# One exponential and a TensorE transpose in the second graph network, and layer 0's norm weight and shift moved to ScalarE in both

### What does this kernel compute?

```python
# network 0, per layer: three products with W, scores, masked exp, normalised; then
h = relu(_layer_norm(ctx, ln_a[l], ln_b[l]))          # (z - mu) / (sigma + eps) * a + b
# network 1, per layer
u = jnp.einsum('bid,bjd->bij', h, h) / temper          # symmetric in i and j
a = jax.nn.softmax(u, axis=-1)
delta = a * adjacency_matrix
attn = delta / (jnp.sum(delta, axis=-1, keepdims=True) + 1e-10)
hl, hs, hr = h @ wl.T + b_l, h @ ws.T + b_s, h @ wr.T + b_r
ctx = (attn * upper) @ hl + diag(attn)[..., None] * hs + (attn * lower) @ hr
h = relu((ctx - mean) / sqrt(var + 1e-12) * g + beta)
```

### What was edited?

In the second network the scores are computed as one symmetric 128x128 product per tile, with all three terms, into one bank. One exponential per tile takes the row maximum as its bias and gives the row sums too; TensorE transposes the result into the other score bank, and the masks read it from there. In both networks layer 0's norm weight and shift are no longer applied by VectorE along the rows. ScalarE scales the rows by the reciprocal deviation (in the second network it subtracts the mean too), TensorE transposes, and ScalarE applies weight, shift and relu to the transposed tile, where they are one value per partition: once to an fp32 tile `F`, once to the rounded high part. The low part is `F` minus the high part.

```diff
 # both networks, ScalarE split_t (network 0 shown)
-act.activation(HT[g][0][:, c, :], bank[...][:, :], ACT.Relu if l else ACT.Copy).then_inc(ht_hi, 1)
+if l == 0:
+    act.activation(HT[g][0][:, c, :], ps, ACT.Copy).then_inc(ht_hi, 1)
+else:
+    act.wait_ge(drained, jobs.drained(("T", l, 1 - g, c), it if g == 1 else it - 1))
+    act.activation(F[:, c, :], ps, ACT.Relu, scale=gain_t[:, c:c + 1], bias=beta_t[:, c:c + 1])
+    act.activation(HT[g][0][:, c, :], ps, ACT.Relu, scale=gain_t[:, c:c + 1], bias=beta_t[:, c:c + 1]).then_inc(ht_hi, 1)
 # both, VectorE split_t, l == 1
-dve.scalar_tensor_tensor(lo, ps[:, :], 0.0, hi, ALU.max, ALU.subtract).then_inc(drained, 1)
+dve.tensor_tensor(lo, F[:, c, :], hi, ALU.subtract).then_inc(drained, 1)
 # both, ScalarE, in instances 1 and 2 of a step, behind the split of the first row tile
+def scale_rows(it, g):
+    act.wait_ge(fc_ready, n + 1)                      # network 1: mb_ready
+    for t in range(GT):                               # network 1: ACT.Identity, bias=MB[:, t:t + 1]
+        ins = act.activation(O[g][:, t, :], O[g][:, t, :], ACT.Copy, scale=FC[:, t:t + 1])
+    ins.then_inc(o_ready, 1)
 # network 0, VectorE statistics, l == 0
-dve.scalar_tensor_tensor(O[g][:, t, :], ps[t][:, 0:D], MV[:, t, 0:1], gain[:, l, :], ALU.subtract, ALU.mult)
+dve.tensor_scalar(O[g][:, t, :], ps[t][:, 0:D], MV[:, t, 0:1], None, ALU.subtract)
 # both, VectorE finish, l == 0
-    ins = dve.scalar_tensor_tensor(O[g][:, t, :], O[g][:, t, :], FC[:, t:t + 1], beta[:, l, :], ALU.mult, ALU.add)
 # network 1, VectorE statistics
+if l == 0:
+    return
 for t in range(GT):
     ins = dve.scalar_tensor_tensor(O[g][:, t, :], O[g][:, t, :], MV[:, t, 0:1], gain[:, l, :], ALU.subtract, ALU.mult)
 # network 1, VectorE finish, l == 0
+dve.scalar_tensor_tensor(MB[:, :], MV[:, :, 0], -1.0, FC[:, :], ALU.mult, ALU.mult).then_inc(mb_ready, 1)
 # network 1, TensorE
-def score_parts(it, l, g):   # 2 x 128x512 cross, 12 x 128x256
-    ...
-def scores(it, l, g):        # adds the copied high-by-low part and its transpose
-    ...
-def shift(it, l, g):         # adds the row maxima's shift matrix
-    ...
+def scores(it, l, g):
+    pe.wait_ge(z_done, it * INST + (l * PAIR + g + 1))
+    pe.matmul(ubank[0][:, :], lhsT=identr[:, :], rhs=flat(cross[:, :, :]), start=True, stop=True)
+    for c in range(KC):
+        pe.wait_ge(drained, jobs.drained(("T", l, g, c), it - (l == 0 and g == 0)))
+        for t in range(GT):
+            cols = slice(t * P, (t + 1) * P)
+            for j, (a, b) in enumerate(TERMS):
+                last = pe.matmul(scores_in[:, t, :], lhsT=HT[g][:, a, c, cols], rhs=HT[g][:, b, c, cols], ...)
+    last.then_inc(u_full, 1)
+def turn(it, l, g):          # where shift stood
+    pe.wait_ge(z_done, n + 2)
+    pe.wait_ge(em_done, n + 1)
+    for t in range(GT):
+        last = pe.transpose(turned[:, t, :], E[:, t, :], ident[:, :])
+    last.then_inc(et_full, 1)
 # network 1, order on TensorE
-    score_parts(*ahead)
-combine(it, l, g, range(0, 1))
-    scores(*ahead)
-combine(it, l, g, range(1, GT))
+    scores(*ahead)
+combine(it, l, g, range(GT))
 # network 1, ScalarE: copy_hlo and the second exps are gone, the first becomes exps
-    ins = act.activation(E[:, b * BT:(b + 1) * BT, :], score(b), ACT.Exp, scale=TEMPER)
 # network 1, VectorE maxima
-dve.tensor_scalar(NM[:, :], MX[:, :], -1.0, None, ALU.mult).then_inc(nm_done, 1)
-dve.tensor_scalar(NT[:, :], as_f32(NM[:, :]), TEMPER, None, ALU.mult).then_inc(bias_ready, 1)
-for t in range(GT):
-    ins = dve.tensor_scalar(SH[:, t, :], ident[:, :], as_f32(NM[:, t:t + 1]), None, ALU.mult)
+dve.tensor_scalar(NT[:, :], MX[:, :], -TEMPER, None, ALU.mult).then_inc(bias_ready, 1)
 # network 1, VectorE mask_exp
-    ins = dve.tensor_tensor(EM[:, side], E[:, :, :], AM[g][:, side], ALU.mult)
+    ins = dve.tensor_tensor(EM[:, side], turned, AM[g][:, side], ALU.mult)
```

More of the change, by code:

```diff
@@ L162, in network0 @@
         bias, gain, beta = (sb(n, [P, LAYERS, D]) for n in ("bias", "gain", "beta"))
+        gain_t, beta_t = sb("gain_t", [P, KC]), sb("beta_t", [P, KC])
+        F = sb("f", [P, KC, GT * P])
         AT = [sb(f"at{g}", [P, GT, P]) for g in range(PAIR)]
@@ L192, in network0 @@
             sem(n) for n in ("var_ready", "sd_ready", "o_ready", "var2_ready", "rs_ready", "nb_ready", "o_out"))
+        fc_ready = sem("fc_ready")
         v_done = sem("v_done")
@@ L239, in _ @@
                     sp.dma_start(dst[:, l], src[l].partition_broadcast(P)).then_inc(c_in, 16)
+            for dst, src in ((gain_t, ln_a), (beta_t, ln_b)):
+                sp.dma_start(dst[:, :], src[0].rearrange("(c p) -> p c", p=P), allow_slow_non_contiguous=True).then_inc(c_in, 16)
             load(0, 1, first=True)
@@ L442, in body @@
                     split_h(it, l, g, 0)
+                    if k in (1, PAIR):
+                        scale_rows(it, k - 1)
                     exps(it, l, g)
@@ L468, in _ @@
                 split_weight(m)
+            act.wait_ge(c_in, 16 * (3 * LAYERS + 2))
             body(0, first=True)
@@ L579, in network0 @@
         V_FINISH, V_RESIDUAL = 2, 4 * GT - 1
-        V_STEPS = INST * (3 * GT - 1 + V_FINISH) + PAIR * V_RESIDUAL
+        V_STEPS = INST * (3 * GT - 1) + PAIR * (V_FINISH - 1) + PAIR * V_FINISH + PAIR * V_RESIDUAL
         @block.vector
@@ L688, in statistics @@
                             own(it, a[t])
-                        dve.scalar_tensor_tensor(O[g][:, t, :], ps[t][:, 0:D], MV[:, t, 0:1], gain[:, l, :],
-                                                 ALU.subtract, ALU.mult).then_inc(drained, 1)
+                        if l == 0:
+                            dve.tensor_scalar(O[g][:, t, :], ps[t][:, 0:D], MV[:, t, 0:1], None, ALU.subtract).then_inc(drained, 1)
+                        else:
+                            dve.scalar_tensor_tensor(O[g][:, t, :], ps[t][:, 0:D], MV[:, t, 0:1], gain[:, l, :],
+                                                     ALU.subtract, ALU.mult).then_inc(drained, 1)
             def finish(now, it, l, g):
                 dve.wait_ge(sd_ready, it * INST + (l * PAIR + g + 1))
+                if l == 0 and g == 1:
+                    dve.wait_ge(o_ready, it * PAIR + 1)
+                elif l == 1 and g == 0:
+                    dve.wait_ge(o_ready, it * PAIR + 2)
                 own(now, step(dve.scalar_tensor_tensor(FC[:, :], SD[:, :], float(np.sqrt(D / (D - 1.0))), WS[:, :], ALU.mult, ALU.add)))
+                dve.wait_ge(drained, jobs.drained(("C", l, g, GT - 1), it))
+                if l < LAYERS - 1:
+                    dve.reciprocal(FC[:, :], FC[:, :]).then_inc(fc_ready, 1)
+                    return
                 own(now, step(dve.reciprocal(FC[:, :], FC[:, :])))
-                dve.wait_ge(drained, jobs.drained(("C", l, g, GT - 1), it))
                 s = {}
                 for t in range(GT):
-                    ins = dve.scalar_tensor_tensor(O[g][:, t, :], O[g][:, t, :], FC[:, t:t + 1], beta[:, l, :], ALU.mult, ALU.add)
[L702 to L706, removed]
+                    s[t] = step(dve.scalar_tensor_tensor(O[g][:, t, :], O[g][:, t, :], FC[:, t:t + 1], beta[:, l, :], ALU.mult, ALU.add))
                 for t in range(GT):
@@ L783, in _ @@
                 split_weight(m)
-            dve.wait_ge(c_in, 16 * 3 * LAYERS)
+            dve.wait_ge(c_in, 16 * (3 * LAYERS + 2))
             body(0, first=True)
@@ L834, in network1 @@
         ident, W, X, O, A, bank, ubank = core.ident, core.W, core.X, core.O, core.A, core.bank, core.ubank
-        identr, ones = sb("identr", [P, P], F32R), sb("ones", [P, P], F32R)
-        cross = sb("cross", [P, BT, 2, P], F32R)
+        identr = sb("identr", [P, P], F32R)
+        cross = sb("cross", [P, GT, P], F32R)
         bias = sb("bias", [P, LAYERS, 3, D])
         gain, beta = (sb(n, [P, LAYERS, D]) for n in ("gain", "beta"))
+        gain_t, beta_t = sb("gain_t", [P, KC]), sb("beta_t", [P, KC])
+        F = sb("f", [P, KC, GT * P])
+        MB = sb("mb", [P, GT])
         AT = sb("at", [P, GT, P])
@@ L864, in network1 @@
         x_free, a_free, stored = ([sem(f"{n}{g}") for g in range(PAIR)] for n in ("x_free", "a_free", "stored"))
[L865 to L868, removed]
+        ht_hi, u_full, z_done, et_full = (sem(n) for n in ("ht_hi", "u_full", "z_done", "et_full"))
+        em_done, es_done, dg_done, p_hi, p_lo = (
+            sem(n) for n in ("em_done", "es_done", "dg_done", "p_hi", "p_lo"))
         hl_hi, hl_lo = sem("hl_hi"), sem("hl_lo")
@@ L871, in network1 @@
             sem(n) for n in ("var_ready", "sd_ready", "o_ready", "var2_ready", "rs_ready", "nb_ready", "o_out"))
-        mx_done, nm_done, bias_ready, den_done = (sem(n) for n in ("mx_done", "nm_done", "bias_ready", "den_done"))
+        mx_done, bias_ready, den_done = (sem(n) for n in ("mx_done", "bias_ready", "den_done"))
+        mb_ready = sem("mb_ready")
         v_done = sem("v_done")
@@ L875, in network1 @@
```

(84 more changed lines are left out.)

23 lines of the change are left out of this document (10 added, 13 removed).

### Where does the old version spend its time?

The page is one execution under the profiler, slowest core; times in us unless marked ns, Lnnn a source line. Parts: engine busy times, 40 slices in busy tenths (PEclk is TensorE's granted clock), DMA queues, the critical chain, the costliest instruction groups (busy, mean ns, idle before and its releaser), DMA issues.

```text
span 1920.0 us, 32356 instructions
## 1 busy us (share of the span) xinstructions
PE 1788.2 (93%) x10312; PEld 1677.2 (87%) x10312; DVE 1500.3 (78%) x3468; ACT 659.2 (34%) x1470; POOL 800.2 (42%) x867
## 2 busy tenths in 40 slices
PE   7999999999999999999699998998989989899994
PEld 6989889898998988898699898998989989899994
DVE  4676766767576676767689989898899988999987
ACT  4233333333333333333433333333323333243332
POOL 2234423433433333443245444554444545455553
PEclk9999999999999999999899999999999999999997
DMA  5010010101101010111300101001010010110100
GB/s 189 1 53 19 17 55 0 53 19 38 34 17 55 0 53 19 36 34 33 108 1 17 55 0 53 19 17 55 0 41 31 17 54 2 36 36 17 53 1 33
DMA packets 58405, 65.76 MB, mean 34 GB/s; under 512 B 18880, under 2 KB 58304, under 8 KB 58304
## 3 DMA queue, kind: packets, MB, share of 16 engines
q1 hardware_dynamic: 58304, 64.76, 10.9%
HBM read 39.58 MB, written 25.17 MB: 34 GB/s over the span
## 4 chain that ended last, share of the span: by engine, by line
PE 24%; DVE 17%; issue 8%; POOL 1%; DVEq 1%; ACT 1%; POOLq 0%; ACTq 0%
PE core_bank L988 15%; PE core_bank L1000 3%; DVE core_o L1312 3%; DVE core_o L1323 2%; DVE core_o L1297 2%; PE core_bank L943 2%; DVE n_st L1301 2%; PE core_u L959 2%; DVE n_hb L1271 2%; DVE n_hs L1271 1%; DVE n_em L1280 1%; DVE n_sh L1259 1%; DVE n_st L1344 1%; PE core_u L955 1%; DVE n_mx L1252 1%
## 5 line engine op out<-in xcount | busy, mean ns | idle before, releaser
L988 PE MATMUL core_bank<-core_w,n_ht 128*128 128x384 f32 x3456 | 637.5, 340 | 53.3 <-DVE n_hs L1271 43.8
L988 PEld LDWEIGHTS core_bank<-core_w,n_ht 128*128 128x128 f32 x3456 | 605.9, 191 | 64.6 <-DVE n_hs L1271 51.1
L306 PE MATMUL core_bank<-n_ht,core_w 128*128 128x512 f32 x1728 | 402.7, 390 | 0.7 <-DVE n_ht L639 0.7
L306 PEld LDWEIGHTS core_bank<-n_ht,core_w 128*128 128x128 f32 x1728 | 323.1, 188 | 66.3 <-DVE n_ht L639 1.1
L1147 POOL TENSOR_TENSOR n_hl<-n_hb,n_hl 128x384 fp32r<-128x384 f32 x256 | 264.8, 1055 | 178.4 <-ACT n_hl L1072 176.2
L1072 ACT ACTIVATE n_hl<-n_hb 128x384 fp32r<-128x384 f32 x256 | 127.3, 523 | 387.8 <-DVE n_hb L1271 387.8
L646 DVE TENSOR_TENSOR n_n<-core_bank,n_n 128x512 fp32r<-128x512 f32 x192 | 128.1, 688 | 148.9 <-ACT n_n L412 131.3
L529 POOL TENSOR_TENSOR n_hl<-n_hb,n_hl 128x384 fp32r<-128x384 f32 x128 | 120.5, 941 | 245.2 <-ACT n_hl L428 217.0
L327 PE MATMUL core_bank<-core_w,n_ht 128*128 128x384 f32 x1152 | 217.3, 337 | 0.0
L412 ACT ACTIVATE n_n<-core_bank 128x512 fp32r<-128x512 f32 x192 | 112.9, 595 | 260.2 <-PE core_bank L306 260.2
L327 PEld LDWEIGHTS core_bank<-core_w,n_ht 128*128 128x128 f32 x1152 | 199.4, 188 | 2.5
(11 more groups left out here) (134 smaller groups left out, 2442.5 us busy)
## 6 DMA issues: line engine op xcount, KB each, us to landing
core_x<-in_x SPq DMA_DIRECT2D x16, 768.0 KB, 4.5
x<-core_o SPq DMA_DIRECT2D x16, 768.0 KB, 3.8
core_x<-x SPq DMA_DIRECT2D x16, 768.0 KB, 4.5
out<-core_o SPq DMA_DIRECT2D x16, 768.0 KB, 3.8
core_a<-in_adj SPq DMA_DIRECT2D x64, 64.0 KB, 3.5
n_raw<-in_L_gnn_W_lin SPq DMA_DIRECT2D x2, 576.0 KB, 7.5
n_raw<-in_L_gnn_Wl SPq DMA_DIRECT2D x2, 576.0 KB, 10.1
n_raw<-in_L_gnn_Wr SPq DMA_DIRECT2D x2, 576.0 KB, 6.9
```

The source lines that it names most:

```text
L306: last = pe.matmul(ps[:, :], lhsT=W[l][side][a][:, k, c * P:(c + 1) * P], rhs=HT[g][b][:, k, :], start=(k == 0 and j == 0), stop=(k == KC ...
L988: last = pe.matmul(ps[:, 0:D], lhsT=HT[g][:, a, c, t * P:(t + 1) * P], rhs=W[l][m][b][:, c, :], start=(c == 0 and j == 0), stop=(c == KC - ...
```

### How long did it take before?

| | before |
|---|---|
| median of 3 timed runs | 1926.84 us (1926.69 to 1927.85) |
| span of the profiled execution | 1920.0 us |
| TensorE (PE) busy | 1788.2 us, 93% |
| VectorE (DVE) busy | 1500.3 us, 78% |
| ScalarE (ACT) busy | 659.2 us, 34% |
| GpSimd (POOL) busy | 800.2 us, 42% |
| PE idle ahead of L306 (first network, score projection) | 0.7 us |
| PE idle ahead of L988 (second network, projection) | 53.3 us, of it 43.8 after DVE n_hs L1271 |
| DVE busy in 400 to 800 us, first network | 265.46 us of 400 |
| DVE busy in 1000 to 1400 us, second network | 364.19 us of 400 |

### What did the forecast say?

TensorE was taken to set the pace in both networks, losing 53.3 us in the second mostly to VectorE. 1926.8 + 32 (second network) + 22 (first) gave about 1980 us, range 1940 to 2012.

### Faster or slower?

The kernel now needs 2.5% more time.

The changed kernel took 1973.29 us (median of 4 runs, 1971.61 to 1977.39) against 1927.24 us for the kernel before (1926.69 to 1927.85). The ratio is 1.0251, with a 95% interval of 1.0237 to 1.0265: slower by some 46 us. The profiled execution had a span of 1969.5 us and itself took 1971.61 us.

What follows compares the result with a forecast made beforehand.

Steps and rivals of the forecast that it cites:

- the first network's term: First network: the projection's last third starts 1 to 2 us late, 16 times, adding 22 us.
- the second network's: Second network: 62 us more TensorE time, some 40 us of waits given back, about 10 us for layer 1's split; net +32.
- The step: The written prediction for this change, covering both networks: about 1980 us, slower.
- the layer 1 split was just in time: First network, before a layer 1 instance: VectorE's three subtractions ended at 521.8, the projection had started at 520.87.
- six activations in place of three: First network, layer 1 split on ScalarE: about +1.4 us, starting the projection's last third 1 to 2 us late.
- VectorE's relief buys nothing there: First network: TensorE's work is unchanged and it sets the pace, so less VectorE work gains no time.
- the subtraction from SBUF: First network's split: subtraction reads two SBUF tiles while GpSimd runs; masking took 1.24 us per 512 columns against 0.63 here.
- 36 short matmuls at 0.12 us: Second network's scores: about 5.0 us, so about 2 us more TensorE time in each of 32 instances, 62 us.
- VectorE's relief gives back some 40 us of waits: Second network: less VectorE work ends some 40 us of TensorE's waits, of 53.3 us lost ahead of L988.
- The layer 1 split: Second network: layer 1's longer split was to cost about 10 us.
- The strongest way to the other side: Short matmuls pipeline at 0.06 us, VectorE's relief removes the second network's waits: about 1900 us; faster given 0.13.

### Why was the prediction right, and which of its terms were not?

The prediction was 1980 us, +54, as +32 in the second network and +22 in the first. It came out at 1973.3 us, +46. The direction, the size and the two places were right; the split between them was not. The traces give +35.3 us to the first network and +14.2 to the second. That the sum still came within 7 us is partly luck: the first network's term was 13 us too small, the second network's 18 us too large, and the second network's loss came from a wait that no term held.

**The first network is the main cause: ScalarE's second set of activations.** The step said that the layer 1 split was just in time, that six activations in place of three make the score projection start 1 to 2 us late, 16 times, and that VectorE's relief buys nothing there. All of this held. From the last product of one instance (one layer of one group of rows) to that of the next, TensorE took 28.7 us instead of 26.5 ahead of each of the 16 layer 1 instances. The other differences in the first network cancel nearly out. With the first network's change alone the kernel took 1952.0 us against 1924.7. With the fp32 copy `F` left out (and weight and shift missing from the low part), so that ScalarE ran three activations instead of six and the row scaling stayed, it took 1922.0 us. That VectorE's relief buys nothing there is read from the trace: TensorE had stood 0.7 us ahead of this projection in all. The delay was mis-sized: 2.2 us instead of 1.4. The term at fault is the cost of one activation. I took it from the rows of before, 0.48 us apart and 595 ns long; with weight and shift given as one value per partition they were 0.66 us apart and 773 ns long to `F`, 783 to the high part (medians). Against that, I feared the subtraction from SBUF would slow to 1.24 us; its median was 0.69 us.

The Trainium skill's page "ScalarE: Activation LUTs", section "What ACT_TABLE_LOAD costs", says that each per-partition pointer operand, scale or bias, adds about 93 ns to an activation. The trace agrees: two operands, 178 and 188 ns. An estimate by this, 595 + 2 x 93 = 781 ns, would have priced each of the six activations rightly.

**The second network's scores cost about what was said, and were paid back in full.** The step said: 36 short matmuls at 0.12 us, some 2 us more TensorE time in each of 32 instances, 62 us in all. They took 4.13 us, 0.115 us each. With cross term and transposes an instance's scores went from 2.79 us (1.93 for the first part, 0.63 for the fix-up, 0.23 for the shift, medians from the start of a group to the start of what follows) to 4.55 (4.20 and 0.35). That is +1.76, or 56 us in 32 instances. What failed is the next term, that VectorE's relief gives back some 40 us of waits. From the network's first to its last combine (an instance's last product), 31 intervals, the kernel took 925.8 us before and 925.0 after. So all of the cost came back, some 55 us. With this part of the change alone the kernel took 1926.4 us against 1924.7. By the step's intervals the repayment is uneven: three instances grew by 1.5, 1.2 and 0.2 us, and the first, where VectorE had held TensorE up most, shrank by 3.6. Its long wait fell from 3.36 to 0.94 us. As idle time the term was nearly right: between first and last combine TensorE's idle time fell from 55.7 to 19.0 us, by 37. What I had left out is the clock, which stood at its lower level after such waits. Granted clock is the number after the POOL column, for 5 us each, kernel before:

```profile
1305.00:1310.00 5.00, 3.42 (x20) 3.10 (x19) 2.50 (x3) 0.52 (x1) 1.59 (x3) 1.00 0.43 126
1310.00:1315.00 5.00, 3.08 (x16) 2.44 (x15) 4.07 (x7) 0.53 (x1) 2.24 (x2) 1.00 0.00 2
1315.00:1320.00 5.00, 3.24 (x11) 3.24 (x12) 5.00 (x9) 0.99 (x2) 2.14 (x2) 0.66 0.45 131
```

And the same place in a step of the kernel after:

```profile
1360.00:1365.00 5.00, 4.70 (x28) 4.38 (x26) 5.00 (x8) 0.17 (x1) 2.29 (x2) 1.00 0.00 0
1365.00:1370.00 5.00, 3.83 (x22) 3.56 (x22) 5.00 (x11) 2.71 (x5) 2.26 (x3) 1.00 0.58 157
```

Before, TensorE had been busy 6.5 of 10 us; in the next 5 us the granted clock stood at the lower of its two levels (1.2 GHz instead of 2.4) for a part, 0.66 on average, and the 18 matmuls behind the wait took 4.74 us. After, it had been busy 8.5 of 10 us, the clock stayed at 1.00 and they took 3.40. An average over hundreds of us, 0.98 and more, hides this. Six such spells lay between first and last combine before, 23.9 us in all at the lower level, and none after. At half the clock they can have cost up to some 12 us (an estimate from these figures). The busy time agrees: with the new scores alone it grew by 44 us, 12 less than the 56 us of added work. Waits and clock together make about 49 of the 55 us; the rest is open.

The page "TensorE: Matmul & The Clock Gate" of the Trainium skill, section "Back-to-back issue gap", gives about 81 ns for each of a stream of 128-column matmuls with their weight loads. By that the 36 would take an estimated 2.9 us. Here they took 4.13, and the measurement decides.

**A term was missing: one wait at the start of the second network.** Nothing in the prediction spoke of it. The change puts ScalarE's wait for all constants ahead of its first split. ScalarE stood 11.79 us there, TensorE 9.56, and the scores behind that ran at the lower clock, 7.94 us instead of 4.13. The network's start up to its first combine took 47.4 us instead of 32.4. With that one wait behind the first split and exponentials, and all else as changed, the kernel took 1958.9 us and the start 34.0 us. It was one line of the change, in what runs once ahead of the loop, and I had read only the loop.

**The layer 1 split costs the second network nothing.** I charged some 10 us. There ScalarE's first activation starts with 3.1 us of projection still ahead of the scores, and the scores take the three chunks one after another, 1.4 us each. In the trace the first chunk's subtraction ended 1.0 us before TensorE came to the scores. The new norm alone even shortened the steady part by 8.1 us; the run took 1924.8 us because the late start ate the gain.

**The strongest way to the other side** was that short matmuls would go at 0.06 us. They did not. With the new scores alone the kernel took 1926.4 us, and with a third of the 36 matmuls left out as well 1884.2 us, 42 us less: their number is what costs.

The parts do not add up to the whole. The first network's change alone cost 27 us and the two parts of the second 1.7 and 0.1 us, 29 together, where the full change cost 46. In the traces, between first and last combine of the second network, the first network's change alone is 4.0 us faster than before, the scores alone 0.9 slower and the norm part alone 8.1 faster. The full change is only 0.7 faster. That makes 10 or 11 of the missing 17. By these figures the norm part's 8.1 us are waits that the scores' part ends as well; the 4.0 us in a network that was not touched are a difference between traces. The rest stays open.

### What carries over to other kernels?

Where a producer delivers just in time, any lengthening of it is paid in full each time, while relief of an engine that TensorE does not wait for buys nothing; the first network shows both. Count matmuls and not columns when they are short, and look at the waits that a change adds ahead of a loop as well as in it. When idle time of the leading engine is removed, look at what its clock did in that idle time.

### What did the runs show of the hardware that I had not expected?

- A matmul of 128 columns took nearly as long as one of 256: from one start to the next 0.111 us (36 per instance, after) against 0.118 (the old scores, before), medians, both fp32r with a weight load each. At 384 columns it was 0.173 us.
- Per-partition scale and bias made a 128x512 activation from PSUM 773 to 783 ns instead of 595, and 0.66 us apart instead of 0.48. An activation with both from SBUF, 128x384, averaged 699 ns.
- VectorE's multiplication of 128x512 took 1277 ns on average with both operands in SBUF and 678 with one in PSUM. In the kernel before, 62 of the 64 multiplications from SBUF ran beside a GpSimd instruction and took 1.19 to 1.36 us. The other two, those of the first instance, ran with GpSimd idle but for 0.02 us and took 0.68 us each. So SBUF alone does not make it slow. With one operand in PSUM it stayed at 0.67 to 0.68 us beside GpSimd too. No run changed GpSimd's work alone. Timeline of the kernel before:

```profile
954.46 0.86 POOL L1147 TENSOR_TENSOR n_hl<-n_hb,n_hl 128x384 fp32r<-128x384 f32 x1 [0.70 <-ACT n_hl L1072]
955.30 1.28 DVE L1280 TENSOR_TENSOR n_em<-n_e,n_am 128x512 f32<-128x512 f32 x2
```

- TensorE's idle time in its row can understate a delay: 19.2 us stood in the matmuls' row and 38.2 in the weight loads', where the intervals between combines show 35.
